# Keys and values by indirect DMA instead of one-hot matmuls, weighted values summed by TensorE, and more of the second norm's sums on ScalarE

### What is the reference?

```python
# x: 4 x 1024 x 256, ctx: 4 x 77 x 256, seg: 4 x 1024 ints in 0..127, 16 heads of 16
xn  = layernorm(x)
q   = heads(xn @ Wq.T);  k, v = split(ctx @ Wkv.T)         # 77 rows of keys and values
g   = seg[:, :, None] - arange(4)                          # four keys for each token
k_s, v_s = k[clip(g, 0, 76)], v[clip(g, 0, 76)]
s   = where(g < 0, -max, (q * k_s).sum(head dim) * 0.25)
x   = x + tanh(g_xattn) * ((softmax(s) * v_s).sum(4) @ Wo.T)
# second layer norm, then a feed-forward of width 1024: activations on 16-bit levels
# of one tensor-wide scale, weights on 8-bit levels, gelu between
x   = x + tanh(g_ffn) * (gelu(q16(layernorm(x)) @ q8(W_in) + b_in) -> q16 -> @ q8(W_out) + b_out)
```

### What was edited?

The projected keys and values of a batch, 96 rows with the edge rows repeated, are copied to SBUF in fp32 and stored to DRAM four times, so that row r of the DRAM table holds the four key and value rows that a token of segment r - 3 needs, 8 KB together. For each tile GpSimd issues one indirect DMA that brings 128 such rows into one of eight slots. VectorE reads the keys and GpSimd the values there; GpSimd only multiplies, in place, and TensorE adds the four weighted rows while it transposes them, in 16 matmuls of a pair instead of four. The one-hot matrices, the table's scale, and ScalarE's copies of values are gone. x's loads of later batches wait behind the first fetches. ScalarE takes the second norm's sums of pairs 3, 4 and 8 to 12 (3, 4, 10 and 12 before), VectorE the first norm's of the whole first batch.

```diff
-        LN2_ACT = (3, 4, 10, 12)
+        LN2_ACT = (3, 4, 8, 9, 10, 11, 12)
...
+        def table_at(b):
+            return bass.AP(tensor=kv_rows[b].tensor, offset=0,
+                           ap=[[KW * 2 * D, KR], [(KW + 1) * 2 * D, KW], [1, 2 * D]])
...
+            def store_table(b):
+                if b == 0:
+                    sp.wait_ge(s_edges, 16 * NB)
+                sp.wait_ge(s_kvrow, b + 1)
+                sp.dma_start(table_at(b), kvrow[:, b, :].unsqueeze(1).broadcast_to([KR, KW, 2 * D])).then_inc(s_table[b], 16)
...
+            store_table(0)
+            sp.wait_ge(*fetched(0))
             sp.dma_start(wo_ld[:], w_o.rearrange("(c p) d -> p c d", p=P)).then_inc(s_wo, 16)
+            load_x(1)
+            sp.wait_ge(*fetched(3))
+            store_table(1)
             sp.dma_start(win_ld[:], w_in.rearrange("(c p) f -> p c f", p=P)).then_inc(s_win, 16)
+            load_x(2)
+            store_table(2)
+            sp.wait_ge(*fetched(6))
             sp.dma_start(wout_ld[:], w_out.rearrange("(c p) d -> p c d", p=P)).then_inc(s_wout, 16)
+            load_x(3)
+            store_table(3)
...
+            def fetch(u):
+                if u == 0:
+                    pool.wait_ge(s_row, 1)
+                if u % (TB // 2) == 0:
+                    pool.wait_ge(s_table[u // (TB // 2)], 16)
+                if u >= NS // 2:
+                    pool.wait_ge(s_oTp, u - NS // 2 + 1)
+                for n in range(2 * u, 2 * u + 2):
+                    pool.indirect_dma_start(kv[:, n % NS].rearrange("p o s d -> p (o s d)"), None, kv_rows[u // (TB // 2)],
+                                            bass.IndirectOffsetOnAxis(row[:, n:n + 1], 0)).then_inc(fetched(n)[0], 16)
...
             def weigh_pair(u, k):
...
-                pool.tensor_tensor(v3, v3, pr[k][:, 0:nt]....broadcast_to([P, nt * KW * H, HD]), ALU.mult).then_inc(s_pv, 1)
-                pool.tensor_tensor(v[:, :, 0:2, :], v[:, :, 0:2, :], v[:, :, 2:4, :], ALU.add).then_inc(s_pv2, 1)
-                pool.tensor_tensor(o[k][:, 0:nt, :], v[:, :, 0, :], v[:, :, 1, :], ALU.add).then_inc(s_o, 1)
+                v4 = kv[:, at:at + nt, :, 1, :].rearrange("p t o (h d) -> p (t o) h d", h=H)
+                pool.tensor_tensor(v4, v4, pr[k][:, 0:nt]....broadcast_to([P, nt * KW, H, HD]), ALU.mult).then_inc(s_pv, 1)
...
-            def copy_v(u, t):
-                act.activation(vsel[u % 2][:, t].rearrange("p o d -> p (o d)"), ps_v[:], ACT.Copy, scale=...).then_inc(s_vc2, 1)
...
+            def sum_o(u, free, dst=ps_o):
+                pe.wait_ge(s_pv, u + 1)
...
                 for t in range(2):
                     for c in range(C):
-                        mm = pe.transpose(dst[:, ...], o[k][:, t, c * P:(c + 1) * P], ident[:])
+                        for off in range(KW):
+                            mm = pe.matmul(dst[:, c * 2 * P + t * P:c * 2 * P + (t + 1) * P],
+                                           kv[:, (2 * u + t) % NS, off, 1, c * P:(c + 1) * P], ident[:],
+                                           start=(off == 0), stop=(off == KW - 1))
...
             def qk(u, k, t):
-                dve.wait_ge(s_kp, n + 1)
-                dve.tensor_tensor(prod[t][:], ps_k[:].rearrange("p (o d) -> p o d", o=KW),
+                dve.wait_ge(*fetched(n))
+                dve.tensor_tensor(prod[t][:], kv[:, n % NS, :, 0, :],
                                   q[k][:, t, :].unsqueeze(1).broadcast_to([P, KW, D]), ALU.mult).then_inc(s_prod, 1)
```

More of the change, by code:

```diff
@@ L38, in flamingo_kernel @@
     KW = 4
-    U = LKV + KW - 1
-    UE = U + KW - 1
+    KR = 96
+    TS = KR + KW - 1
+    NS = 8
     C = D // P
@@ L125, in flamingo_kernel @@
         prod = pair("prod", [P, KW, D])
-        vsel = [a_r.put(f"vsel{i}", [P, 2, KW, D], F32) for i in range(2)]
-        o, oT, xn2 = pair("o", [P, 2, D]), pair("oT", [P, C, 2 * P]), pair("xn2", [P, 2, D])
+        oT, xn2 = pair("oT", [P, C, 2 * P]), pair("xn2", [P, 2, D])
         pr = pair("pr", [P, 2, KW, H])
@@ L151, in flamingo_kernel @@
         wout_ld = pre2_r.put("wout_ld", [P, FC, D], F32)
+        early_r = Region((pre2_r.at + 31) // 32 * 32, 2 * FC * D)
+        unread = [early_r.put(f"unread{i}", [P, 2, D], BF16) for i in range(2)]
+        unread2 = early_r.put("unread2_", [P, 4, D], BF16)
         w_i16 = pre2_r.put("w_i16", [P, FC, D], I16)
@@ L156, in flamingo_kernel @@
         seg_c = keep_r.put("seg_c", [P, NT], F16)
[L157 to L160, removed]
+        row = keep_r.put("row", [P, NT], I32)
+        kv_rows = [nc.dram_tensor(f"kv_rows{b}", (TS, KW * 2 * D), F32, kind="Internal").ap() for b in range(NB)]
         xr = [bc_r.put(f"xr{i}", [P, C, GT], I16) for i in range(2)]
@@ L194, in flamingo_kernel @@
         s_wqTp, s_wqT, s_woTp, s_woT = sem("wqT_in_psum"), sem("wqT_ready"), sem("woT_in_psum"), sem("woT_ready")
-        s_kv, s_kvscale, s_kvhi, s_kvlo = sem("kv_in_psum"), sem("kv_scale"), sem("kv_hi_ready"), sem("kv_lo_ready")
-        s_oh, s_neg = sem("onehot_ready"), sem("neg_ready")
+        s_kv, s_kvrow = sem("kv_in_psum"), sem("kv_rows_ready")
+        s_table = [sem(f"kv_table{b}_stored") for b in range(NB)]
+        s_edges = sem("kv_table_edges_filled")
+        s_got = [sem(f"kv_slot{i}_fetched") for i in range(NS)]
+        s_neg = sem("neg_ready")
         s_winTp, s_winq, s_w8p, s_w8 = sem("winT_in_psum"), sem("win_quantised"), sem("win8_in_psum"), sem("win8_ready")
@@ L206, in flamingo_kernel @@
         s_sum1, s_nmean1, s_ssq1 = sem("x_sums"), sem("x_minus_means"), sem("x_square_sums")
[L207 to L210, removed]
+        s_segc, s_row = sem("segments_clamped"), sem("table_rows_ready")
         s_mv, s_ve, s_rstd, s_nb = sem("mean_var_ready"), sem("var_eps_ready"), sem("rstd_ready"), sem("norm_bias_ready")
@@ L274, in flamingo_kernel, with fetched @@
         ON_ACT = (3, FC - 1)
-        BIN_AT = NB * U
+        BIN_AT = NB * KR
+        def fetched(n):
+            return s_got[n % NS], 16 * (n // NS + 1)
         def by_dve(f):
@@ L294, in _, with load_x @@
             sp.dma_start(xres[:, TB // 2:TB, :], x_d[0, :, TB // 2:TB, :]).then_inc(s_x[0], 16)
+            for b in range(NB):
+                sp.dma_start(edges_at(kv_rows[b].tensor), edges_at(x.tensor)).then_inc(s_edges, 16)
+            def store_table(b):
[3 more added lines that the diff above has]
+                sp.dma_start(table_at(b), kvrow[:, b, :].unsqueeze(1).broadcast_to([KR, KW, 2 * D])).then_inc(s_table[b], 16)
+            def load_x(b):
+                sp.dma_start(xres[:, TB * b:TB * (b + 1), :], x_d[b]).then_inc(s_x[b], 16)
+            store_table(0)
+            sp.wait_ge(*fetched(0))
             sp.dma_start(wo_ld[:], w_o.rearrange("(c p) d -> p c d", p=P)).then_inc(s_wo, 16)
+            load_x(1)
+            sp.wait_ge(*fetched(3))
+            store_table(1)
             sp.dma_start(win_ld[:], w_in.rearrange("(c p) f -> p c f", p=P)).then_inc(s_win, 16)
-            for b in range(1, NB):
-                sp.dma_start(xres[:, TB * b:TB * (b + 1), :], x_d[b]).then_inc(s_x[b], 16)
+            load_x(2)
+            store_table(2)
+            sp.wait_ge(*fetched(6))
             sp.dma_start(wout_ld[:], w_out.rearrange("(c p) d -> p c d", p=P)).then_inc(s_wout, 16)
[L300 to L304, removed]
+            load_x(3)
+            store_table(3)
             for g in range(NG - 1):
@@ L357, in inv_std2 @@
                     pool.tensor_tensor(rstd[k][:], ve[k][:], consts[:, TB:TB + 2], ALU.pow).then_inc(s_rstd, 1)
+            def fetch(u):
[8 more added lines that the diff above has]
+                                            bass.IndirectOffsetOnAxis(row[:, n:n + 1], 0)).then_inc(fetched(n)[0], 16)
             def weigh_pair(u, k):
                 nt = 2 if u < NP - 1 else 1
-                v = vsel[k][:, 0:nt]
-                pool.wait_ge(s_vc2, 2 * u + nt)
+                at = 2 * u % NS
+                for t in range(nt):
+                    pool.wait_ge(*fetched(2 * u + t))
                 pool.wait_ge(s_p, u + 1)
[L365 to L368, removed]
-                pool.tensor_tensor(v[:, :, 0:2, :], v[:, :, 0:2, :], v[:, :, 2:4, :], ALU.add).then_inc(s_pv2, 1)
-                pool.wait_ge(s_pv2, u + 1)
-                if first(u, 2):
-                    pool.wait_ge(s_oTp, u - 1)
-                pool.tensor_tensor(o[k][:, 0:nt, :], v[:, :, 0, :], v[:, :, 1, :], ALU.add).then_inc(s_o, 1)
+                v4 = kv[:, at:at + nt, :, 1, :].rearrange("p t o (h d) -> p (t o) h d", h=H)
+                pool.tensor_tensor(v4, v4, pr[k][:, 0:nt].rearrange("p t o h -> p (t o) h").unsqueeze(3)
+                                   .broadcast_to([P, nt * KW, H, HD]), ALU.mult).then_inc(s_pv, 1)
             def step(i, k):
@@ L378, in step @@
                         b = INV_AT.index((i, t)) + 1
-                        inv_std1(b + 3, slice(b * TB, (b + 1) * TB))
+                        inv_std1(b + 1, slice(b * TB, (b + 1) * TB))
```

(142 more changed lines are left out.)

166 lines of the change are left out of this document (53 added, 113 removed).

### What did one profiled run look like?

How to read it: one execution, slowest core, us unless ns; L and a number is a source line. 1 busy time by engine, 2 the same in 40 slices (tenths; PEclk the granted TensorE clock), 3 DMA queues, 4 the chain that set the end, 5 groups by cost and what they waited for, 6 DMA issues and landing times.

```text
span 300.0 us, 6240 instructions
## 1 busy us (share of the span) xinstructions
PE 283.5 (95%) x1994; PEld 220.1 (73%) x1994; DVE 269.8 (90%) x522; ACT 254.9 (85%) x518; POOL 158.5 (53%) x101
## 2 busy tenths in 40 slices
PE   6999999999999999999998989999999899999992
PEld 6777787888878888887888844444444688888882
DVE  0899999999999999999999788999997799999992
ACT  2779998799899998789876789889889699999990
POOL 2135789979989889989989202333333001111111
PEclk9999999999999999999999999999999999999999
DMA  7994112000000000000000001111111004444446
GB/s 206 331 414 134 58 39 66 2 0 3 1 0 3 1 2 0 2 0 1 3 0 2 0 3 70 70 70 70 70 70 72 0 0 73 72 70 70 70 70 140
DMA packets 7605, 17.46 MB, mean 58 GB/s; under 512 B 1414, under 2 KB 3918, under 8 KB 7198
## 3 DMA queue, kind: packets, MB, share of 16 engines
q1 hardware_dynamic: 5167, 12.80, 11.7%
q0 software_dynamic: 1008, 3.67, 8.0%
q10 hardware_dynamic: 1407, 0.69, 0.8%
HBM read 7.82 MB, written 7.86 MB: 52 GB/s over the span
## 4 chain that ended last, share of the span: by engine, by line
PE 52%; DVE 31%; POOL 5%; issue 5%; ACT 3%; DMA 2%; ACTq 0%; DVEq 0%; POOLq 0%
PE bank L1098 19%; PE bank L1065 18%; DVE prod L1171 9%; DVE bank L1177 6%; PE bank L856 5%; PE bank L836 4%; DVE xres L1226 2%; POOL vsel L366 2%; DVE xmax L1232 2%; PE bank L814 2%; POOL vsel L369 2%; DMA bin_ld<-in_L_ffn_b_in_dram 2%; DVE bn L1141 1%; DVE srec L1201 1%; DVE smax L1188 1%
## 5 line engine op out<-in xcount | busy, mean ns | idle before, releaser
L836 PE MATMUL bank<-kvtab,onehot 80*128 80x256 f16 x512 | 62.8, 273 | 2.4 <-ACT vsel L520 1.4
L366 POOL TENSOR_TENSOR vsel<-vsel,pr 128x2048 f32<-128x2048 f32 (+1 forms) x16 | 57.2, 3576 | 13.4 <-DVE pr L1207 13.4
L836 PEld LDWEIGHTS bank<-kvtab,onehot 80*128 80x128 bf16 x512 | 49.3, 98 | 12.4 <-ACT vsel L520 2.7
L716 ACT ACTIVATE hidden<-bank,bin__58,zscale 128x512 f32 x64 | 49.3, 778 | 5.0
L1065 PE MATMUL bank<-xhi,win 128*128 128x512 f16 x128 | 48.5, 379 | 0.3 <-DVE xhi L1455 0.3
L1065 PE MATMUL bank<-xlo,win 128*128 128x512 f16 x128 | 48.5, 379 | 0.1
L1529 DVE SCALAR_TENSOR_TENSOR hlo<-hq,rel_wout,hhi 128x512 f16<-128x512 int16 x64 | 45.8, 748 | 0.0
L1473 DVE TENSOR_REDUCE hmax<-hidden (+1 forms) x31 | 36.8, 1215 | 5.6 <-ACT hidden L716 5.3
L1171 DVE TENSOR_TENSOR prod<-bank,q 128x1024 f32<-128x1024 f32 x32 | 38.9, 1216 | 1.8 <-PE bank L836 1.8
L1098 PE MATMUL bank<-wout,hlo 128*128 128x256 f16 x256 | 38.4, 273 | 0.6 <-DVE hlo L1529 0.6
L1177 DVE TENSOR_REDUCE bank<-prod 128x64 f32<-128x1024 f32 x32 | 38.7, 1213 | 0.2
(11 more groups left out here) (170 smaller groups left out, 508.0 us busy)
## 6 DMA issues: line engine op xcount, KB each, us to landing
out_dram<-xres SPq DMA_DIRECT2D x7, 512.0 KB, 2.6
out_dram<-y POOLq DMA_DIRECT2D x7, 512.0 KB, 5.3
xres<-in_x_dram SPq DMA_DIRECT2D x3, 1024.0 KB, 16.8
onehot<-onehot SPq DMA_DIRECT2D x9, 160.0 KB, 2.6
xres<-in_x_dram SPq DMA_DIRECT2D x2, 512.0 KB, 7.0
win_ld<-in_L_ffn_W_in_dram SPq DMA_DIRECT2D x1, 1024.0 KB, 12.3
wout_ld<-in_L_ffn_W_out_dram SPq DMA_DIRECT2D x1, 1024.0 KB, 21.1
wkv_ld<-in_L_xattn_Wkv_dram SPq DMA_DIRECT2D x1, 512.0 KB, 5.0
```

The costliest lines, as they stand in the source:

```text
L366: pool.tensor_tensor(v3, v3, pr[k][:, 0:nt].rearrange("p t o h -> p (t o h)").unsqueeze(2) .broadcast_to([P, nt * KW * H, HD]), ALU.mult). ...
L716: act.activation(hidden[:, g, f, :], bank, ACT.Gelu, bias=bin_[:, f:f + 1], scale=zscale[:, f:f + 1]).then_inc(s_h, 1)
L836: mm = pe.matmul(dst[:, off * D:(off + 1) * D], onehot[0:U, off, bass.ds(tile * P, P)], kvtab[:, b, part, col:col + D], start=(part == 0), ...
```

### How long did it take before?

| what | before |
|---|---|
| time, median of 3 (lowest to highest) | 303.52 us (302.12 to 304.03) |
| span of the profiled execution | 300.0 us |
| busy over the span: PE / DVE / ACT / POOL | 283.5 / 269.8 / 254.9 / 158.5 us |
| DMA traffic | 17.46 MB, mean 58 GB/s |
| software queue of GpSimd | 3.67 MB, 8.0% of 16 engines' span |
| first product of queries and keys starts | 16.83 us |
| residual add of pair 2 / pair 12 / pair 15 starts | 59.92 / 149.54 / 168.16 us |
| last pair's values on GpSimd: weighing, two sums | from 152.46 us: 3.69, 2.37, 1.28 us |
| feed-forward's first wide matmuls start | 177.58 us |
| batch of eight gather matmuls, alone on the chain | 0.88 us |
| four transposes of one pair | 0.44 us |
| one-hot build and low half of a batch's table, on VectorE | 0.74 us each |

### What happened to the run time?

Slower: a run takes 16.0% more time than it did.

The changed kernel takes 351.69 us (351.22 to 351.94, 4 runs) against 303.60 us of the kernel before in the same job: ratio 1.160, 95% interval 1.156 to 1.163. The profiled span went from 300.0 to 349.4 us. The change made the kernel 48 us slower.

What follows compares the result with a forecast made beforehand. VectorE, busy 14.77 of 15 us in attention's steady part, was taken to set the pace. 303.5 - 4.4 - 3.4 - 2.3 + 3 gave about 296.4, plus half a microsecond: 297 us, 80% range 288 to 316.

Steps and rivals of the forecast that it cites:

- VectorE's own work: Attention's steady part: VectorE loses 4.4 us of one-hot builds and low halves and 3.4 us of norm sums.
- The start: Before the first key product: the projected table goes to DRAM and returns as 1 MB gathers, estimated at +3 us.
- early loads that meet gathers: At the start: loads that share the DMA with gathers add half a microsecond.
- The tail: End of attention: the last pair's two GpSimd sums (3.65 us) leave for 1.3 us more of TensorE, -2.3 us.
- GpSimd's two sums: Last pair, end of attention: these sums, 3.65 us, were to leave the chain.
- The sums given to ScalarE: Second norm's sums of pairs 8, 9 and 11 leave VectorE, which was to save 3.4 us.
- The other 4.4 us of VectorE: Attention stage: VectorE loses three one-hot builds and three low halves of 0.74 us, 4.4 us.
- The strongest rival: Attention's gathers run at 230 GB/s, last keys near 173 us, kernel about 325 us; slower by over 1% had 0.25.

### Why was the prediction wrong?

The forecast was 297 us, with 60% for a faster kernel, as VectorE would lose 7.8 us in a stretch where it is the fullest engine, the tail 2.3 us, and the start would cost 3 us. Measured were 351.69 us against 303.60. Two things make most of the 48 us: products of keys and queries that stand still beside GpSimd, 19 to 22 us, and a start that had lost 23.8 us by pair 2; they overlap a little in the first pairs.

- **VectorE's own work: the step that failed most, and the largest single cause.** The prediction's sum has no term for the products of keys and queries: it left them unchanged, without a reason, when their keys moved from PSUM to SBUF. In 14 of the 16 pairs the second product falls into GpSimd's weighing and then ends about 1.1 us after it: products took 2.13 us in the mean (1.22 before), 29 us more of VectorE. Two runs show that this is the cause. With both products done before the weighing starts, and no other edit, the kernel took 331.7 us; with the key operand read from PSUM, overlap and gathers kept, 329.4 us (one run) with products of 1.21 us; the kernel before took 302.2 us in that job. Some 19 to 22 of the 48 us lost are this one collision. From the residual add of pair 2 to that of pair 13 it took 98.2 us before and 117.5 after the change, 99.7 with the products done early and 98.5 with the operand in PSUM, so it is nearly all that these steps lost. The Trainium skill, "SBUF — State Buffer", section "Who interferes with whom", says that a VectorE instruction with two SBUF inputs contends with a GpSimd instruction that reads SBUF. The trace agrees: 4.41 us beside a weighing, 1.22 alone.

- **The start: the mechanism was right, its size was not.** The trip of the table through DRAM was put at 3 us, although the two transfers it was made of were put at 2.6 and 2.5. The first product started 10.9 us later (27.68 against 16.83): the projection ended at 15.8 us, and then came a copy of 0.7 us, the store with 4.3, the issue of the gather with 0.8 and the first gather with 5.8. What the prediction dismissed with half a microsecond, early loads that meet gathers, cost another 9.4: x's second batch was issued behind the first gather, took 14.6 us, and ScalarE's in-order program kept the first exp behind it. With those loads issued early the kernel took 344.2 us, 7.5 less; its first product came 1.0 us later. By pair 2 the start had lost 23.8 us. With early loads and the products done early together it took 326.6 us and the start still lost 16.0. Its chain of waits puts 13.9 of them, up to the first product, on the trip through DRAM; no run takes that trip away, so this part is read from the chain and not shown by an experiment.

- **The tail: wrong in sign, and in both of its terms.** The prediction took TensorE's sum of 16 matmuls as 12 more of a transpose's price, 1.3 us a pair. Each is recorded as two instructions, and a pair's sum took 3.6 to 3.8 us where the transposes took 0.45 to 0.66. GpSimd's two sums, 3.65 us, gave nothing when they left the chain: they are those of the pair before the last, and TensorE's next step waits for the last pair's probabilities too, which in the kernel before came from VectorE at 159.77 us, 0.18 us ahead of the end of these sums. So 6.2 us were lost instead of 2.3 gained. With three quarters of the summing left out for the last two pairs, that stretch fell by 5.4 us.

- **The sums given to ScalarE: no 3.4 us.** Moved alone, in the kernel before, they gave nothing (303.8 against 302.4 us). The prediction took the fullest engine for the only one that sets the pace. In the kernel whose product read PSUM, the four steps from pair 8 to pair 12 took 8.4 us each (8.9 before), which suggests that the moved work is worth about 2 us once the other engines and the products have room; other work is gone there too, so it isn't shown. The other 4.4 us of VectorE, one-hot builds and table halves, lay between 26.8 and 54.2 us, in the start, and no run separates them from its loss.

- **The strongest rival, gathers slower than 414 GB/s and a kernel of about 325 us, named the right side for the wrong reason.** GpSimd's queue moved 37.23 MB in 32.9% of 349.4 us, 115 us; without the 3.67 MB of output sums, which took 24 us before, that is 33.6 MB in 91 us, by this estimate 369 GB/s. The rival had the last keys late because of the rate; in the changed kernel VectorE waited for gathers only up to 72.9 us, 11.0 us in all, so in the steady part the transfers hide, and what they cost is the wait for the first ones. The same section of the Trainium skill says that DMA never contends with a compute engine; the products of 1.21 us beside running gathers agree.

The four stretches add up to the loss: 23.8 at the start, 17.5 and 1.8 in the steps up to pair 13, 6.2 in the tail, 49.3 us of profiled span.

### What carries over to other kernels?

When an operand moves from PSUM to SBUF, look at what GpSimd does at that moment: a VectorE instruction that now has both inputs in SBUF may stand still for the length of a GpSimd instruction (here 4.41 us instead of 1.22). Read it from the spread of one group (median 1.23 us, longest 4.43) and from ends that follow another engine's end by a constant; here the order of two instructions won back 20.0 us. Before work is moved off a full engine, look how full the others are, and price a new trip through memory as a chain of landings, with every load that stands behind it in an in-order program.

### What did the runs show of the hardware that was not expected?

- GpSimd waits in turn where the product starts first. In the changed kernel 11 issues of gathers began inside a product, and each ended 0.80 to 0.89 us after that product's end; one that began at 136.53 us (product 136.48 to 137.70) took 2.05 us, where the issues outside products took 0.93 to 1.23. The one weighing that began inside a product, at 45.14 us, took 4.49 us where the other full ones took 3.67 to 3.70. In the kernel whose product read PSUM no issue after 63 us took more than 1.02 us, beside products or not.
- TensorE's granted clock fell where the kernel starved it. From 30 to 45 us TensorE was busy 6.64 of 15 us at a mean granted clock of 0.63, and in the kernel with early loads and the products done early 5.87 us at 0.50, the lower of its two levels (1.2 GHz). At a mean of 0.83, from 125.5 to 135.8 us, behind a pause of 2.04 us, a pair's sum took 5.21 us instead of 3.6 to 3.8. The kernel before had 1.00 through this stage.
